# Dense block of a graph network: refills from the unfolded matrix after the last eviction, first row tiles loaded two tiles ahead

## The chip, the cores and the metric

The kernel runs on one core of a Trainium2 chip. The metric is the device time of one execution in microseconds (us); a lower time is better. Matmuls run on TensorE (PE), element work on VectorE (DVE), ScalarE (ACT) and GpSimd (POOL); transfers are issued by SyncE (SP), ACT and POOL, and are carried by 16 DMA engines.

## The reference

Four layers on 1250 nodes with 1024 features, each with a residual. The change touches the part from the first layer to the start of the third.

```
# layer 1: two graph layers (mean over neighbours), then the residual
h    = relu(x' @ W_self0 + mean(x') @ W_neigh0 + b0)           # x' = layernorm(x)
x1   = x + h @ W_self1 + mean(h) @ W_neigh1 + b1
# layer 2: a 1024 x 1024 matrix that is unfolded from two small tensor trains
W    = einsum('abcd,cefg->abefdg', G1, G2).reshape(512, 512)    # real and imaginary
x2   = x1 + layernorm(x1) @ [[Wr, Wi], [-Wi, Wr]].T + bias
# layer 3: h = layernorm(x2) @ W_att, attention over edges; layer 4: mixture of experts
```

## The kernel before, in words

The nodes are cut into T = 10 tiles of P = 125 rows. The block that the change touches is `dense_phase`, five stages one after the other on every engine, between about 326 us and 1147 us of the span: `self0` and `self1` (class `Aggregate`), `neigh1`, `ffn` and `att_h` (class `Project`), in the order self0, neigh1, self1, ffn, att_h. Each engine runs its own hand-written list of instructions; semaphores order them.

**Aggregate**, for each tile t on PE: `neighbours(t)`, 40 matmuls of the counts matrix of the tile (`counts`, one buffer, 125x1250) with all rows of the projected features `gh` and `gl`, whose last tile the stage before evicts; then `own(t)`, 48 matmuls of the tile's transposed rows (`xt`) with the stage's weights `wh` and `wl`. ACT scales the sums, POOL adds the bias and in self1 the residual rows (`x_own`), DVE adds both into `y`, and SP stores `y`. SP's list for a tile is: counts of t when `neighbours(t-1)` is done, `xt` of t when `own(t-1)` is done, `x_own` of t, and the store of tile t-1. All of these go through SP's one queue.

**Project**, for each tile on PE: `turn` (8 transposes of the tile's rows, in ffn of the normalized rows `xn`) and 48 matmuls ("products"). Rows are loaded by SP into two buffers `x[0]` and `x[1]`. The turn of the first tile lies in the middle of the last `own` of the Aggregate before; that of the second lies ahead of the last two weight slices of the first products; that of the third between the two halves of the second tile's products. In ffn DVE takes the statistics of a row tile when it has landed, POOL makes the factor, and DVE writes `xn`. POOL also adds the ffn bias row to the row tile (`bias_of`, semaphore `biased_ready`), and the load of tile 2 waits for the first of these adds, since it takes the buffer of tile 0.

**Weights.** A stage's matrix has eight slices k of 128 rows. A slice is loaded into one of four slots of `raw`, ACT converts it to `wh` (`convert`), DVE writes the rest to `wl` (`split`), and ACT then loads the slice four further on into that slot (`refill`). The refills of self1's slices 4 to 7 therefore load slices 0 to 3 of the ffn matrix, which POOL unfolds during neigh1 and writes to memory (`w_ffn`, semaphore `unfold_stored`). The unfolding uses the space of `x_own`, `mean`, `y` and `bias_row`, so self1's first `x_own` and its bias row also wait for `unfold_stored`. Between the conversions of slices 6 and 7 of self1 lies neigh1's last eviction (`scalar_tail`, then DVE's `vector_tail`), which the end of the first `neighbours` needs.

Of the kernel before, what the change touches and what calls it, by code (L numbers as in the profile page):

```python
# [11 lines left out]
T, K, H = N // P, D // 128, D // 2  # L12
# [16 lines left out]
class Map:  # L29


    def __init__(self, nc, at, name):
        self.nc, self.at, self.name = nc, at, name
# [10 lines left out]
def node_rows(x, t):  # L44

    return x[bass.ds(t * P, P), :]


def load_counts(eng, counts, counts_by_src, done, t):

    eng.dma_start(counts[:, :, :].bitcast(F32),
                  counts_by_src[bass.ds(t, 1), :, :, :].rearrange("o s k d -> (o s) k d")).then_inc(done, 16)


class Dense:


    SLOTS = 4

    def __init__(self, nc, ctx, weights, wh, wl, gh, gl, counts, scores):  # L60
        self.nc, self.weights = nc, weights
# [6 lines left out]
        local = Map(nc, RAW_AT, "dense")  # L68
        self.raw = local("raw", [128, self.SLOTS, D])
        self.unfold_at = local.at  # L70
# [28 lines left out]

        self.raw_loaded = [nc.alloc_semaphore(f"dense_raw_loaded{i}") for i in range(self.SLOTS)]  # L100
        self.made = nc.alloc_semaphore("dense_made")
        self.ident_ready = nc.alloc_semaphore("dense_ident_ready")

    def load_slice(self, eng, n):

        slot = n % self.SLOTS
        rows = self.weights[n // K][n % K * 128:(n % K + 1) * 128, :]
# [3 lines left out]
class WeightSlices:  # L111


    def __init__(self, nc, d, name, index, before):
        sem = lambda s: nc.alloc_semaphore(f"{name}_{s}")
        self.d, self.index, self.before = d, index, before
        self.high, self.low, self.used = sem("w_high"), sem("w_low"), sem("w_used")

    def convert(self, act, k):

        d, n = self.d, self.index * K + k
        act.wait_ge(d.raw_loaded[n % d.SLOTS], 16 * (n // d.SLOTS + 1))
        if self.before is not None and k < K - 1:
            act.wait_ge(self.before.used, k + 1)
        elif self.before is not None:

            act.wait_ge(self.before.last_used, 2 * T)
        act.activation(d.wh[:, k, :], d.raw[:, n % d.SLOTS, :], ACT.Copy).then_inc(self.high, 1)
        if k:
            self.refill(act, k - 1)  # L130

    def refill(self, act, k):

        n = self.index * K + k + self.d.SLOTS
        if n < len(self.d.weights) * K:
# [9 lines left out]
class Aggregate:  # L145
# [30 lines left out]
    def turned_free(self, eng):  # L176

        eng.wait_ge(self.mean_scaled, 2 * (T - 1))

    def sync(self, sp):  # L180
        d = self.d

        def loads_of(t, first):
            if not first:


                sp.wait_ge(self.agg_ready, 2 * t)
                load_counts(sp, d.counts, self.counts_by_src, self.counts_loaded, t)
                sp.wait_ge(self.own_ready, 2 * t)
            elif self.before is not None:  # L190
                for u in range(2):
                    sp.wait_ge(self.before.xt_stored[u], 16 * (T // 2))
                sp.wait_ge(self.before.acc_ready, 2 * T)
            sp.dma_start(d.xt[1][:, :, :, :].bitcast(F32),
                         self.xt_in[bass.ds(t, 1), :, :, :, :].rearrange("o p a k n -> (o p) a k n")).then_inc(self.xt_loaded, 16)
            if self.residual is not None:
                if not first:

                    sp.wait_ge(self.mean_ready, 2 * t)
                else:  # L200
                    sp.wait_ge(self.before.unfold_stored, 64 * (H // 128))
                sp.dma_start(d.x_own[:, :], node_rows(self.residual, t)).then_inc(self.x_loaded, 16)

        def store(t):
            sp.wait_ge(self.y_ready, 2 * t + 2)
            sp.dma_start(node_rows(self.out, t), d.y[:, :]).then_inc(self.y_stored, 16)

        loads_of(0, True)
        with sp.Fori(1, T - 1) as t:
            loads_of(t, False)  # L210
            store(t - 1)
        loads_of(T - 1, False)
        for t in range(2):
            self.after.load(sp, t, t, 0)
        store(T - 2)
        store(T - 1)

    def gpsimd(self, pool):
        d = self.d
# [33 lines left out]
    def scalar(self, act):  # L253
        d = self.d
        if self.before is None:
            for n in range(d.SLOTS):
                d.load_slice(act, n)
        for k in range(K - 1):
            if self.before is not None and k == K // 2 + 1:

                act.wait_ge(self.before.unfold_stored, 64 * (H // 128))
            self.w.convert(act, k)
        if self.before is not None:
            self.before.scalar_tail(act)
        self.w.convert(act, K - 1)
        if self.before is None:
            act.wait_ge(self.once, 32)
        self.w.refill(act, K - 1)

        def scale(t, u):  # L270

            act.wait_ge(self.y_ready, 2 * t)
            act.wait_ge(self.agg_ready, 2 * t + 2)
            for j in range(2):
                act.activation(d.mean[j][:, :], d.agg[u][j][0:P, :], ACT.Copy,  # L275
                               scale=d.dinv[:, bass.ds(t, 1)]).then_inc(self.mean_scaled, 1)

        with act.Fori(0, T // 2 - 1) as pair:
            for u in range(2):
                scale(pair * 2 + u, u)  # L280
        scale(T - 2, 0)
# [112 lines left out]
class Project:  # L394
# [60 lines left out]
    def load(self, sp, t, u, pair):  # L455

        if isinstance(t, int) and t < 2:
            if isinstance(self.before, Project):
                sp.wait_ge(self.before.turned_ready, T - 1 + t)
                sp.wait_ge(self.before.biased_ready, T - 1 + t)  # L460
                self.before.out_stored(sp, t)
            else:
                self.before.out_stored(sp, T - 3)
        else:
            sp.wait_ge(self.turned_ready, t - 1)
            if self.result == "residual":
                sp.wait_ge(self.biased_ready, t - 1)
            if isinstance(self.before, Project):
                self.before.out_stored(sp, (u, pair))
        sp.dma_start(self.d.x[u][:, :], node_rows(self.rows, t)).then_inc(self.x_loaded[u], 16)  # L470
# [6 lines left out]
    def sync(self, sp):  # L477

        def step(pair, u):
            self.load(sp, pair * 2 + (u + 2), u, pair + 1)  # L480
            if self.xt_out is not None:
                self.store_xt(sp, pair * 2 + u, u)

        if isinstance(self.before, Aggregate):

            self.before.out_stored(sp, T - 2)
            step(0, 0)
            step(0, 1)
            self.before.out_stored(sp, T - 1)
        else:  # L490
            step(0, 0)
            step(0, 1)
        if self.counts_ahead is not None:
            load_counts(sp, *self.counts_ahead, 0)
        with sp.Fori(1, T // 2 - 1) as pair:
            for u in range(2):
                step(pair, u)
        if isinstance(self.after, Project):
            for t in range(2):
                self.after.load(sp, t, t, 0)  # L500
        if self.xt_out is not None:
            for t in (T - 2, T - 1):
                self.store_xt(sp, t, t % 2)
# [1978 lines left out]
```

## Time and profile before

| what | value |
|---|---|
| time, median of 3 runs | 1806.14 us (1802.59 to 1808.28) |
| the profiled execution | 1803.21 us, its span 1801.5 us |
| mean granted TensorE clock | 0.947 of full |
| PE busy | 1584.1 us (88% of the span) |
| DVE, ACT, POOL busy | 760.9, 407.3, 438.8 us |
| PE busy from 326 to 536 us (self0) | 203.29 of 210 us |
| PE busy from 536 to 664 us (neigh1) | 126.32 of 128 us |
| PE busy from 664 to 870 us (self1) | 193.75 of 206 us |
| PE busy from 870 to 922 us (end of self1, start of ffn) | 36.88 of 52 us |
| PE busy from 922 to 1100 us (ffn, att_h) | 176.89 of 178 us |

Read it as follows: in this block PE is the engine with the most work, so its idle time is what can be won; the stretches of the table show where that lies. The span is the time from the first to the last instruction of the profiled execution.

### The profile page before, as it was taken

Reading aid. Unit: us, or ns where it says so; the run is one execution under the profiler, and the core shown is the slowest. Engines: PE = TensorE matmul, PEld = TensorE weight load, DVE = VectorE, ACT = ScalarE, POOL = GpSimd, SP = SyncE. Lnnn points to the kernel's source line nnn. Section 1 sums busy time; section 2 is a strip of 40 time slices with the busy share of each in tenths; the row PEclk is TensorE's granted clock in tenths of the full one; section 3 lists DMA queues with packets and bytes.
Section 4 is the critical chain, followed back from the end, with each engine's and each line's share of the span. In section 5 each row is a group of like instructions: output and inputs, shape, how many; then the busy total and the mean of one; then the engine's idle time right before and its main releaser. Section 6 shows DMA issues by size and latency. Waiting matters only on the chain. (4 is left out here: it accounts for less than half of the span.)

```text
span 1801.5 us, 24047 instructions
## 1 busy us (share of the span) xinstructions
PE 1584.1 (88%) x7651; PEld 1294.0 (72%) x7652; DVE 760.9 (42%) x1331; ACT 407.3 (23%) x635; POOL 438.8 (24%) x487
## 2 busy tenths in 40 slices
PE   1999999699999989999889999598983399979996
PEld 0676676577777867777668878477762299979995
DVE  7766664200023231000534565478775533353311
ACT  2112211200012121000200211123333044553421
POOL 5000000011114672223322100123333133342322
PEclk9999999899999999999989999799995599999998
DMA  3233332632236444333432310112224175786433
GB/s 122 98 104 95 113 98 81 228 111 101 107 137 232 186 165 146 144 128 131 172 126 86 117 53 31 63 59 109 109 101 151 65 223 147 206 238 190 93 70 81
DMA packets 62882, 226.00 MB, mean 125 GB/s; under 512 B 17403, under 2 KB 18171, under 8 KB 60663
## 3 DMA queue, kind: packets, MB, share of 16 engines
q1 hardware_dynamic: 44832, 159.43, 25.1%
q0 software_dynamic: 9888, 35.67, 8.2%
q10 hardware_dynamic: 8116, 30.29, 5.1%
q8 instruction: 28, 0.46, 0.1%
q14 instruction: 18, 0.15, 0.0%
HBM read 148.40 MB, written 76.98 MB: 125 GB/s over the span
## 5 line engine op out<-in xcount | busy, mean ns | idle before, releaser
L782 PE MATMUL dense_own<-wh,dense_xt 128*125 128x512 f32 x480 | 192.9, 402 | 2.9 <-issue 1.8
L784 PE MATMUL dense_own<-wh,dense_xt 128*125 128x512 f32 x480 | 190.3, 396 | 0.0
L783 PE MATMUL dense_own<-wl,dense_xt 128*125 128x512 f32 x480 | 189.7, 395 | 0.0
L338 PE MATMUL dense_agg<-gh,counts 125*125 125x512 f32 x400 | 160.9, 402 | 22.5 <-DVE gl L726 12.3
L300 DVE TENSOR_TENSOR dense_y<-dense_own,dense_mean 125x512 f32<-125x512 f32 x40 | 25.8, 686 | 326.5 <-PE dense_own L347 326.1
L339 PE MATMUL dense_agg<-gl,counts 125*125 125x512 f32 x400 | 159.7, 399 | 0.0
L1332 PE MATMUL neigh_counted<-graph_hot_src,graph_hot_dst 128*125 128x416 f16 (+1 forms) x612 | 123.2, 356 | 13.9 <-DVE graph_hot_src L1274 13.9
L345 PE MATMUL dense_own<-wh,dense_xt 128*125 128x512 f32 x320 | 127.3, 398 | 4.3 <-DVE wl L142 4.3
L347 PE MATMUL dense_own<-wh,dense_xt 128*125 128x512 f32 x320 | 127.0, 397 | 0.0
L346 PE MATMUL dense_own<-wl,dense_xt 128*125 128x512 f32 x320 | 126.4, 395 | 0.0
L1332 PEld LDWEIGHTS neigh_counted<-graph_hot_src,graph_hot_dst 128*125 128x125 f16 x612 | 76.4, 139 | 59.9 <-DVE graph_hot_src L1274 41.9
L1274 DVE TENSOR_SCALAR graph_hot_src<-graph_node,graph_src 128x1250 f16<-128x1250 f16 x204 | 117.3, 575 | 0.0
L782 PEld LDWEIGHTS dense_own<-wh,dense_xt 128*125 128x125 f32 x480 | 89.5, 186 | 25.0 <-issue 2.2
L338 PEld LDWEIGHTS dense_agg<-gh,counts 125*125 125x125 f32 x400 | 75.7, 189 | 42.9 <-DVE gl L726 12.7
L784 PEld LDWEIGHTS dense_own<-wh,dense_xt 128*125 128x125 f32 x480 | 89.4, 186 | 23.1
L783 PEld LDWEIGHTS dense_own<-wl,dense_xt 128*125 128x125 f32 x480 | 89.5, 186 | 21.6
L1716 PE MATMUL att_acc<-gh,att_ph 125*125 125x512 f32 x200 | 82.8, 414 | 14.0 <-DVE att_pl L1641 14.0
L275 ACT ACTIVATE dense_mean<-dense_agg,dense_dinv 125x512 f32<-125x512 f32 x36 | 22.8, 684 | 307.2 <-PE dense_agg L339 305.1
L339 PEld LDWEIGHTS dense_agg<-gl,counts 125*125 125x125 f32 x400 | 75.4, 188 | 19.2
L1272 DVE TENSOR_SCALAR graph_hot_dst<-graph_node,graph_dst 128x125 f16 (+1 forms) x204 | 59.9, 294 | 55.4 <-PE neigh_counted L1332 40.9
L1717 PE MATMUL att_acc<-gl,att_ph 125*125 125x512 f32 x200 | 81.2, 406 | 0.0
L1718 PE MATMUL att_acc<-gh,att_pl 125*125 125x512 f32 x200 | 80.7, 404 | 0.0
(306 smaller groups left out, 3273.0 us busy)
## 6 DMA issues: line engine op xcount, KB each, us to landing
dense_xt<-xt SPq DMA_DIRECT2D x20, 1000.0 KB, 5.0
expert_up_raw<-in_gate_up_t SPq DMA_DIRECT2D x16, 1056.0 KB, 5.1
counts<-counts_by_src SPq DMA_DIRECT2D x20, 610.4 KB
xt<-neigh_xt SPq DMA_DIRECT2D x10, 1000.0 KB, 10.2
xt<-dense_xt SPq DMA_DIRECT2D x10, 1000.0 KB, 8.8
dense_x<-x SPq DMA_DIRECT2D x20, 500.0 KB
dense_raw<-in_w_self ACTq DMA_DIRECT2D x16, 512.0 KB
expert_down_raw<-in_down_t SPq DMA_DIRECT2D x16, 512.0 KB, 6.4
```

What stands on the lines that cost most here:

```text
L338: pe.matmul(d.agg[u][j][0:P, :], d.counts[:, k, :], d.gh[0:P, k, cols], start=k == 0, stop=False)
L339: ins = pe.matmul(d.agg[u][j][0:P, :], d.counts[:, k, :], d.gl[0:P, k, cols], start=False, stop=k == T - 1)
L345: pe.matmul(d.own[u][j][0:P, :], xt[:, 0, k, :], d.wh[:, k, cols], start=k == 0, stop=False)
L346: pe.matmul(d.own[u][j][0:P, :], xt[:, 0, k, :], d.wl[:, k, cols], start=False, stop=False)
L347: return pe.matmul(d.own[u][j][0:P, :], xt[:, 1, k, :], d.wh[:, k, cols], start=False, stop=k == K - 1)
L782: pe.matmul(d.own[u][j][0:P, :], d.xt[u][:, 0, k, :], d.wh[:, k, cols], start=k == 0, stop=False)
L783: pe.matmul(d.own[u][j][0:P, :], d.xt[u][:, 0, k, :], d.wl[:, k, cols], start=False, stop=False)
L784: return pe.matmul(d.own[u][j][0:P, :], d.xt[u][:, 1, k, :], d.wh[:, k, cols], start=False, stop=k == K - 1)
L1274: dve.tensor_scalar(hot_src[h][:, :], graph.node[:, :], graph.src[:, bass.ds(c * TILES + h, 1)], None, ALU.is_equal).then_inc(hot_ready, 1)
L1332: mm = pe.matmul(counted[0:P, j, 0:n], hot_dst[h][:, :], hot_src[h][:, at:at + n], start=False, stop=False)
L1716: pe.matmul(acc[u][j][0:P, :], ph[u][:, k, :], gh[0:P, k, cols], start=k == 0, stop=False)
L1717: pe.matmul(acc[u][j][0:P, :], ph[u][:, k, :], gl[0:P, k, cols], start=False, stop=False)
```

## The change

Three edits to the dense block, none to a computation. (1) In self1, whose next stage reads the unfolded matrix (`next_unfolded`), ACT no longer waits for `unfold_stored` ahead of converting slice 5; the four refills from `w_ffn` and the wait stand together behind the conversion of slice 7. (2) In both Aggregates the loop of SP ends a tile earlier, and the loads of row tiles 0 and 1 of the next stage stand ahead of the loads of tile 8 instead of behind those of tile 9; they wait for the store of tile 6 instead of that of tile 7. (3) The load of row tile 2 stands ahead of the store of tile 9 instead of behind it.

```diff
-        if k:
+        if k and not (self.next_unfolded and k > K - d.SLOTS):
             self.refill(act, k - 1)
...
         loads_of(0, True)
-        with sp.Fori(1, T - 1) as t:
+        with sp.Fori(1, T - 2) as t:
             loads_of(t, False)
             store(t - 1)
-        loads_of(T - 1, False)
         for t in range(2):
             self.after.load(sp, t, t, 0)
-        store(T - 2)
-        store(T - 1)
+        for t in range(T - 2, T):
+            loads_of(t, False)
+            store(t - 1)
...
         for k in range(K - 1):
-            if self.before is not None and k == K // 2 + 1:
-
-                act.wait_ge(self.before.unfold_stored, 64 * (H // 128))
             self.w.convert(act, k)
...
-        self.w.refill(act, K - 1)
+        if self.w.next_unfolded:
+
+            act.wait_ge(self.before.unfold_stored, 64 * (H // 128))
+            for k in range(K - d.SLOTS, K):
+                self.w.refill(act, k)
+        else:
+            self.w.refill(act, K - 1)
...
-                self.before.out_stored(sp, T - 3)
+                self.before.out_stored(sp, T - 4)
...
             self.before.out_stored(sp, T - 2)
-            step(0, 0)
+            self.load(sp, 2, 0, 1)
+            self.before.store(sp, T - 1)
+            if self.xt_out is not None:
+                self.store_xt(sp, 0, 0)
             step(0, 1)
```

SP in self1 before, from behind its loop: loads of tile 9 (counts, xt, x_own), row tiles 0 and 1 of ffn (`dense_x_2298` and `dense_x_2299` are the buffers `x[0]` and `x[1]`), the stores of tiles 8 and 9 (`x<-dense_y`), row tiles 2 and 3.

```order
L51 DMA counts<-counts_by_src 125x1250 [waits self1_agg_ready]
L194 DMA dense_xt_2297<-xt 128x2000 [waits self1_own_ready]
L202 DMA dense_x_own<-in_x 125x1024 [waits self1_mean_ready]
L470 DMA dense_x_2298<-x 125x1024 [waits self1_y_stored]
L470 DMA dense_x_2299<-x 125x1024 [waits self1_y_stored]
L206 DMA x<-dense_y 125x1024 [waits self1_y_ready] x2
L470 DMA dense_x_2298<-x 125x1024 [waits ffn_biased_ready,ffn_turned_ready,self1_y_stored]
L470 DMA dense_x_2299<-x 125x1024 [waits ffn_biased_ready,ffn_turned_ready]
```

The same place now, from behind the shorter loop, with the loads and stores of tiles 8 and 9 written out.

```order
L477 DMA dense_x_2298<-x 125x1024 [waits self1_y_stored]
L477 DMA dense_x_2299<-x 125x1024 [waits self1_y_stored]
L51 DMA counts<-counts_by_src 125x1250 [waits self1_agg_ready]
L201 DMA dense_xt_2297<-xt 128x2000 [waits self1_own_ready]
L209 DMA dense_x_own<-in_x 125x1024 [waits self1_mean_ready]
L185 DMA x<-dense_y 125x1024 [waits self1_y_ready]
L51 DMA counts<-counts_by_src 125x1250 [waits self1_agg_ready]
L201 DMA dense_xt_2297<-xt 128x2000 [waits self1_own_ready]
L209 DMA dense_x_own<-in_x 125x1024 [waits self1_mean_ready]
L185 DMA x<-dense_y 125x1024 [waits self1_y_ready]
L477 DMA dense_x_2298<-x 125x1024 [waits ffn_biased_ready,ffn_turned_ready,self1_y_stored]
L185 DMA x<-dense_y 125x1024 [waits self1_y_ready]
```

Row tiles 0 and 1 moved from behind the loads of tile 9 to ahead of the counts of tile 8, and row tile 2 moved ahead of the last store, which now stands behind its waits. SP in self0 moves in the same way.

ACT at the start of self1 before, from the conversion of slice 4 (`wh<-dense_raw`) to the last refill; `gh<-dense_own` is neigh1's last eviction.

```order
L128 ACTIVATE wh<-dense_raw 128x1024 [waits neigh1_w_used,dense_raw_loaded0]
L108 DMA dense_raw<-in_w_self 128x1024 [waits self1_w_low]
L128 ACTIVATE wh<-dense_raw 128x1024 [waits neigh1_w_used,dense_raw_loaded1,neigh1_unfold_stored]
L108 DMA dense_raw<-w_ffn 128x1024 [waits self1_w_low]
L128 ACTIVATE wh<-dense_raw 128x1024 [waits neigh1_w_used,dense_raw_loaded2]
L108 DMA dense_raw<-w_ffn 128x1024 [waits self1_w_low]
L625 ACTIVATE gh<-dense_own 125x512 [waits neigh1_acc_ready] x2
L128 ACTIVATE wh<-dense_raw 128x1024 [waits neigh1_acc_ready,dense_raw_loaded3]
L108 DMA dense_raw<-w_ffn 128x1024 [waits self1_w_low] x2
```

The same place now.

```order
L131 ACTIVATE wh<-dense_raw 128x1024 [waits neigh1_w_used,dense_raw_loaded0]
L109 DMA dense_raw<-in_w_self 128x1024 [waits self1_w_low]
L131 ACTIVATE wh<-dense_raw 128x1024 [waits neigh1_w_used,dense_raw_loaded1]
L131 ACTIVATE wh<-dense_raw 128x1024 [waits neigh1_w_used,dense_raw_loaded2]
L635 ACTIVATE gh<-dense_own 125x512 [waits neigh1_acc_ready] x2
L131 ACTIVATE wh<-dense_raw 128x1024 [waits neigh1_acc_ready,dense_raw_loaded3]
L109 DMA dense_raw<-w_ffn 128x1024 [waits self1_w_low,neigh1_unfold_stored]
L109 DMA dense_raw<-w_ffn 128x1024 [waits self1_w_low] x3
```

The wait for `unfold_stored` moved from ahead of slice 5 to behind slice 7, with the four refills behind it.

## Rows read from the trace of the kernel before

**Rows 1.** PE's waits from 326 to 1146 us: total us, times, longest us.

```profile
PE dense_agg L773 <- DVE dense_ffn_xn L687: 13.3, 3, 8.1
PE dense_agg L338 <- DVE gl L726: 12.3, 1, 12.3
PE dense_own L782 <- issue: 1.8, 1, 1.8
PE dense_agg L773 <- DMA dense_x<-h: 1.7, 1, 1.7
```

**Rows 2.** Timeline of PE, start of self1: start, us, instruction [idle before].

```profile
679.96 0.79 PE L338 MATMUL dense_agg<-gh,counts 125*125 125x512 f32 x1 [12.25 <-DVE gl L726]
...
686.78 0.39 PE L345 MATMUL dense_own<-wh,dense_xt 128*125 128x512 f32 x1
...
697.94 0.40 PE L338 MATMUL dense_agg<-gh,counts 125*125 125x512 f32 x1
```

**Rows 3.** Timelines of ACT and DVE at the same place.

```profile
663.66 0.34 ACTq L108 DMA_DIRECT2D dense_raw<-in_w_self  x1
675.86 1.06 ACT L128 ACTIVATE wh<-dense_raw 128x1024 fp32r<-128x1024 f32 x1 [12.93 <-DMA w_ffn<-unfold_minus]
...
654.98 10.34 DVE L142 TENSOR_TENSOR wl<-dense_raw,wh 128x1024 fp32r<-128x1024 f32 x5 [1.14 <-ACT wh L128]
```

**Rows 4.** Timeline of SP's queue, the first load of self1 behind the unfolding.

```profile
675.85 0.30 SPq L202 DMA_DIRECT2D dense_x_own<-in_x  x1
```

**Rows 5.** Stretches of that start: busy times, PEclk, DMA share of 16 engines, GB/s.

```profile
677.00:687.00 10.00, 7.04 (x23) 5.57 (x24) 4.73 (x5) 2.89 (x4) 0.00 (x0) 0.68 0.94 267
687.00:690.00 3.00, 3.00 (x14) 2.41 (x13) 0.00 (x0) 1.27 (x2) 1.10 (x1) 1.00 0.32 128
```

**Rows 6.** Stretches of the same view inside tiles of self0 and self1.

```profile
822.00:826.00 4.00, 4.00 (x18) 3.17 (x18) 0.48 (x1) 0.00 (x0) 0.00 (x0) 1.00 0.78 278
...
834.00:839.00 5.00, 5.00 (x23) 4.01 (x22) 0.00 (x0) 0.00 (x0) 2.10 (x2) 1.00 0.31 130
...
484.00:489.00 5.00, 5.00 (x23) 3.98 (x22) 0.00 (x0) 0.00 (x0) 0.00 (x0) 1.00 0.29 115
```

**Rows 7.** The page's DMA issues: KB each, median us from issue to landing.

```profile
dense_xt<-xt SPq DMA_DIRECT2D x20, 1000.0 KB, 5.0
```

**Rows 8.** Timeline of SP's queue, tiles 6 to 8 of self0, then of self1.

```profile
481.50 0.29 SPq L206 DMA_DIRECT2D h<-dense_y  x1
489.42 0.26 SPq L51 DMA_DIRECT2D counts<-counts_by_src  x1
500.55 0.36 SPq L194 DMA_DIRECT2D dense_xt<-xt  x1
...
822.66 0.28 SPq L206 DMA_DIRECT2D x<-dense_y  x1
830.59 0.27 SPq L51 DMA_DIRECT2D counts<-counts_by_src  x1
841.73 0.36 SPq L194 DMA_DIRECT2D dense_xt<-xt  x1
```

**Rows 9.** Timeline of PE, turns of ffn's third and fourth tile.

```profile
916.75 1.93 PE L773 MATMUL dense_agg<-dense_ident,dense_ffn_xn 125*128 125x125 f32 x8 [8.07 <-DVE dense_ffn_xn L687]
...
931.43 0.81 PE L773 MATMUL dense_agg<-dense_ident,dense_ffn_xn 125*128 125x125 f32 x6
```

**Rows 10.** Timeline of DVE, statistics of ffn's first and third row tile.

```profile
874.56 1.29 DVE L671 BATCH_NORM_STATS2 dense_stats<-dense_x 125x6 f32<-125x512 f32 x2 [11.12 <-DMA dense_x<-x]
...
913.42 1.29 DVE L671 BATCH_NORM_STATS2 dense_stats<-dense_x 125x6 f32<-125x512 f32 x2 [10.70 <-DMA dense_x<-x]
```

**Rows 11.** Timeline of SP's queue, ffn's row tiles from the third on.

```profile
901.98 54.98 SPq L470 DMA_DIRECT2D dense_x<-x  x6
```

**Rows 12.** Timeline of POOL, the first bias add of ffn.

```profile
889.64 2.39 POOL L522 TENSOR_TENSOR dense_ffn_biased<-dense_x,dense_ffn_bias_row 125x1024 f32<-125x1024 f32 x1 [5.85 <-DMA dense_ffn_bias_row<-in_ffn_bias]
```

**Rows 13.** The stretch behind the wait of rows 9: busy times, PEclk, DMA share.

```profile
912.20:922.40 10.20, 5.65 (x18) 4.76 (x19) 6.16 (x13) 1.07 (x2) 3.26 (x4) 0.50 0.24 84
```

More of the change, by code:

```diff
@@ L58 @@
     SLOTS = 4
+    UNFOLDED = 3
     def __init__(self, nc, ctx, weights, wh, wl, gh, gl, counts, scores):
@@ L116, in __init__ @@
         self.d, self.index, self.before = d, index, before
+        self.next_unfolded = index + 1 == d.UNFOLDED
         self.high, self.low, self.used = sem("w_high"), sem("w_low"), sem("w_used")
@@ L178, in turned_free, with store @@
         eng.wait_ge(self.mean_scaled, 2 * (T - 1))
+    def store(self, sp, t):
+        sp.wait_ge(self.y_ready, 2 * t + 2)
+        sp.dma_start(node_rows(self.out, t), self.d.y[:, :]).then_inc(self.y_stored, 16)
     def sync(self, sp):
@@ L202, in loads_of @@
                 sp.dma_start(d.x_own[:, :], node_rows(self.residual, t)).then_inc(self.x_loaded, 16)
-        def store(t):
-            sp.wait_ge(self.y_ready, 2 * t + 2)
-            sp.dma_start(node_rows(self.out, t), d.y[:, :]).then_inc(self.y_stored, 16)
+        store = lambda t: self.store(sp, t)
         loads_of(0, True)
-        with sp.Fori(1, T - 1) as t:
+        with sp.Fori(1, T - 2) as t:
             loads_of(t, False)
             store(t - 1)
-        loads_of(T - 1, False)
         for t in range(2):
             self.after.load(sp, t, t, 0)
-        store(T - 2)
-        store(T - 1)
+        for t in range(T - 2, T):
+            loads_of(t, False)
+            store(t - 1)
     def gpsimd(self, pool):
```

## The prediction

> **What bounds the kernel now.** I read the page's busy times first, then PE's waits over the dense block, then the timelines around each wait. PE is the busiest engine, so what counts is where it idles there [rows 1]: 13.3 us in three waits for ffn's normalized rows and 1.8 us just between them (the one put down to "issue"), 12.3 us for neigh1's last eviction at the start of self1, and 1.7 us for a row tile at the start of neigh1. The change aims at all of these, 29 us together. Two of them also cost clock: behind the 12.25 us wait the 22 remaining matmuls of `neighbours(0)` take 6.8 us from 679.96 to 686.78 [rows 2], where 22 at the 0.2325 us of the next 48 (11.16 us to 697.94) would take 5.1: 1.7 us lost. Behind the 8.07 us wait PE works 5.65 us at a granted clock of 0.50, 1.2 GHz in place of 2.4: 2.8 us lost [rows 9, 13].
>
> The second thing to read is DMA. A transfer of 125 rows keeps a share of 0.32 of the engines busy, about five of sixteen, and moves 130 GB/s [rows 6]; with `x_own` and a store queued at once the share does not rise. So row tiles, counts, `x_own` and stores share five engines, one after the other. A row tile (125x1024 floats, 0.512 MB) takes 3.9 us there, counts (0.625 MB) 4.8.
>
> The Trainium skill ("DMA: Bandwidth & Descriptors", "Why a DMA increments its semaphore by 16 and not by 1") says why: a hardware-queue transfer uses the largest number of engines up to 16 that divides its outer dimensions, five for 125, and always the lowest-numbered ones. The share agrees. With five sixteenths of the 435 GB/s that the same page gives for all sixteen, the three loads of part 2 would take 0.6 us less than I count below.
>
> **Part 2, self0 and self1: loads two tiles ahead.** Row tiles 0 and 1 now stand ahead of the counts of tile 8 and wait for a store that was issued just before. What is late next is the counts. A handing-over price first: a 1000 KB load lands 5.0 us after issue [rows 7]; at 278 GB/s [rows 6] its bytes take 3.7, and since that stretch holds slower bytes too I take 1.6 us of overhead, 0.9 ahead of the first byte and 0.7 behind the last.
>
> In self1 the counts of tile 8 are the last bytes of their stretch, 834 to 839 [rows 6]; taking off 4.8 us, the store of tile 6 (issued at 822.66 [rows 8]) is through at 834.2 and seen at 834.9. Then two row tiles and the counts, 1.65 MB at 130 GB/s, 12.7 us: 834.9 + 0.9 + 12.7 + 0.7 = 849.2. PE needs the counts when `own(7)` ends, shortly ahead of the `xt` load at 841.73 [rows 8]: it waits 7.6 us. Below: without the wait on the store the queue is still full, 6.0. Above: 9. The clock adds 1.7 to 2.8; I take 2.2. **Self1: +9.8 us.**
>
> Self0 has no `x_own`, and its queue is empty by 489 [rows 6]. The same sum from 488.8 gives 503.8, against a need at 500.4 [rows 8]: 3.4 us, between 1.7 and 5. Whether the clock drops in so short a wait no row tells, 0 to 2.8; I take 1.2. **Self0: +4.6 us.** Behind both, `xt` and the store of tile 7 slip by as much and are wanted 9 us later than the counts, so they add nothing; without that cover `xt` would add 2.4 us.
>
> **Parts 2 and 3, start of ffn.** Before, DVE idles 11.12 us for row tile 0, which lands at 874.56 behind `xt` and `x_own` of tile 9, and 10.70 us for row tile 2, which lands at 913.42 [rows 10] because it was issued behind the last store, at 901.98 [rows 11]. With row tile 0 there early, its statistics lie beside `own(9)` of PE, the first turn and DVE's splits come some 5 us sooner, and the first three waits, 7.0 us together (13.3 + 1.8 less 8.07 [rows 1, 9]), go. PE then wants the third turn at 916.75 - 8.07 - 7.0 = 901.7 [rows 9]. Row tile 2 may be issued when the first bias add ends, 892.0 before [rows 12], some 3 to 5 us sooner now since POOL no longer waits for the first factor. With 7 us to land (5.0 for a load alone, 11.4 before) and the 3.3 us from 913.42 to 916.75, the turn is ready at 898 to 900; with 11.4 us it is 2 us late. So the 8.07 us go too, and the 2.8 of the clock: 13.3 + 1.8 + 2.8 = 17.9, between 15 and 17.9. I take **-17.4 us**. The last store now stands behind that load's wait, but only the fourth row tile waits for it, which has a tile (12 us) of cover.
>
> **Part 3, start of neigh1.** The same removes up to 1.7 us. But the unfolding starts with self0's last store, not with neigh1's work, so a PE that arrives earlier at self1 waits there longer (next part). **0 us**, between -1.7 and 0.
>
> **Part 1, start of self1.** ACT now goes on from its refill at 663.66 instead of 675.86 [rows 3]: slice 5, slice 6 when it has landed (about 667, an estimate from the 5 us to land), then the eviction near 669. DVE's splits at 2.07 us each [rows 3] bring PE's data to 670.6 instead of 679.96. That wins 9.3 us and, at full clock, 1.7 more: `own(0)` ends at 686.9 instead of 697.94. Late next is the counts load of tile 1. It stands on SP behind `x_own`, which still waits for `unfold_stored` until 675.85 [rows 4]. At that moment `x_own` and the bias row (0.512 MB each), five sixteenths of the four refills (0.655 of 2.1 MB) and now these counts (0.625) want the five engines: 2.30 MB, 17.7 us. The crowd shows: share 0.94 to 687, then 0.32, five engines, to 690 [rows 5], although the counts were issued only near 687. SP's queue holds the most and ends last: 675.85 + 0.9 + 17.7 + 0.7 = 695.2. PE waits from 686.9 to 695.2, and `neighbours(1)` starts 2.8 us sooner than before, less 2.2 for the clock. **-0.6 us**, between -11 (counts not late) and +2 (unfolding slowed by DVE working beside it). The four refills themselves come later and cost nothing: ffn converts them a whole stage later.
>
> **Sum.** 9.8 + 4.6 - 17.4 + 0 - 0.6 = -3.6 us: 1799.6 for the profiled execution of 1803.21, and 1802.5 against the median of 1806.14, which is 2.9 above it. That is 0.2%; about 0.3% (5.4 us) is what a measurement tells from no change.
>
> **Rivals.**
> - *The early loads are hidden* (no wait for counts in either Aggregate). Against it stand five busy engines and a queue in order; for it only PE's slack of 2 to 3 us behind the counts. -3.6 - 14.4: 1788. Chance 0.08.
> - *Tile 1's counts come in time at the start of self1*, if its queue gets more than its share there: PE goes on at 686.9, -11: 1792. Chance 0.07.
> - *The bias row's bytes run on other engines than the five.* Then the five carry 1.79 MB, 13.8 us, the counts land at 691.3, 3.9 us sooner: 1798.6. Against it: the five were then free by 686, and they are busy to 690 [rows 5]. Chance 0.10. The Trainium skill ("DMA: Bandwidth & Descriptors", the section named above) says that a transfer issued by GpSimd takes its engines from a cursor that moves round, so they need not be the lowest.
> - *Slower: row tile 2 is no earlier.* It waits for the first bias add, and the last store waits behind it. If the ffn bias row, issued by POOL into the same crowd, is late and the add ends near 899 instead of by 891, the 8.07 us and their 2.8 of clock stay: 1813.4. It decides at 891. For it: POOL already waited 5.85 us for that row [rows 12]. Chance 0.12.
> - *The early row tile 0 doesn't help*, because xn's space is free only when `neighbours(9)` ends and POOL's work beside DVE takes the rest: the first 7.0 us stay, 1809.5. Chance 0.10.
>
> **How the numbers follow.** The sum has 0.53; its own range, from the bounds above, is 1797 to 1808. A fifth of it lies below 1800.7. Faster by over 0.3%: 0.08 + 0.07 + 0.07 of the third rival's 0.10 + 0.10 of the sum's = 0.32. Slower: 0.12 and 0.01 from the sum, 0.13. The rest, 0.55, is the same. The range leaves out the first rival and the far side of the slower one: 1791 to 1811.
>
> **What would show it.** Right: PE waits of 3 and 8 us on L338 at tile 8 of self0 and self1, released by counts; a wait of about 8 us for counts at tile 1 of self1 in place of 12.25 at the eviction; no wait over 1 us at ffn's first three turns. Wrong: counts of tile 8 in time, a third turn that still waits, or a clock that falls more often than the waits explain.

## The result, and the profile after

The changed kernel takes 1810.31 us (median of 9 runs, 1808.62 to 1814.83) against 1805.04 us before (9 runs, 1802.59 to 1810.18): a ratio of 1.003 with a 95% interval of 1.0016 to 1.0043. It is slower by 0.3%, 5.3 us, where the prediction had 0.2% faster. The profiled execution takes 1810.31 us, its span is 1808.6 us, 7.1 more than before, and the mean granted clock is 0.944 (before 0.947).

PE's waits in the block, of the changed kernel (total us, times, longest us):

```profile
PE dense_agg L345 <- DMA counts<-counts_by_src: 25.4, 3, 10.7
...
PE dense_agg L345 <- DVE gl L736: 2.9, 1, 2.9
PE dense_own L792 <- DVE dense_xt L712: 1.8, 1, 1.8
PE dense_agg L783 <- DVE dense_ffn_xn L697: 0.6, 1, 0.6
```

Against [rows 1] the 13.3 us for `xn`, the 12.3 us for the eviction and the 1.7 us for neigh1's row tile are nearly gone, 24 us together, and 25.4 us of waits for counts stand in their place, of which there were none. (The lines between, waits for `dense_ident` and `wl` at the start of the block and one behind its end, are the same in both traces.) The timeline of PE in the changed kernel shows where: tile 8 of self0, the start of self1, its tile 1, its tile 8, and ffn's first three turns.

```profile
505.69 0.79 PE L345 MATMUL dense_agg<-gh,counts 125*125 125x512 f32 x1 [5.09 <-DMA counts<-counts_by_src]
...
676.13 0.50 PE L345 MATMUL dense_agg<-gh,counts 125*125 125x512 f32 x1 [2.91 <-DVE gl L736]
...
704.88 0.79 PE L345 MATMUL dense_agg<-gh,counts 125*125 125x512 f32 x1 [10.66 <-DMA counts<-counts_by_src]
...
861.07 0.79 PE L345 MATMUL dense_agg<-gh,counts 125*125 125x512 f32 x1 [9.70 <-DMA counts<-counts_by_src]
...
898.25 1.02 PE L783 MATMUL dense_agg<-dense_ident,dense_ffn_xn 125*128 125x125 f32 x8
...
913.83 1.07 PE L783 MATMUL dense_agg<-dense_ident,dense_ffn_xn 125*128 125x125 f32 x8 [0.64 <-DVE dense_ffn_xn L697]
923.07 1.02 PE L783 MATMUL dense_agg<-dense_ident,dense_ffn_xn 125*128 125x125 f32 x8
```

SP's queue in the changed kernel, at tile 8 of self0, the start and tile 8 of self1, and at ffn's third row tile:

```profile
489.62 0.66 SPq L477 DMA_DIRECT2D dense_x<-h  x2
490.33 0.34 SPq L51 DMA_DIRECT2D counts<-counts_by_src  x1
500.64 0.35 SPq L201 DMA_DIRECT2D dense_xt<-xt  x1
...
684.42 0.30 SPq L209 DMA_DIRECT2D dense_x_own<-in_x  x1
685.05 0.29 SPq L51 DMA_DIRECT2D counts<-counts_by_src  x1
694.38 0.37 SPq L201 DMA_DIRECT2D dense_xt<-xt  x1
...
844.46 0.66 SPq L477 DMA_DIRECT2D dense_x<-x  x2
845.16 0.34 SPq L51 DMA_DIRECT2D counts<-counts_by_src  x1
851.40 0.35 SPq L201 DMA_DIRECT2D dense_xt<-xt  x1
...
909.16 0.26 SPq L477 DMA_DIRECT2D dense_x<-x  x1
916.14 0.27 SPq L185 DMA_DIRECT2D x<-dense_y  x1
```

The counts of tile 8 go out 0.7 us behind the two row tiles and PE starts on them 15.4 and 15.9 us later (490.33 to 505.69, 845.16 to 861.07). Stretches of the same trace around tile 8 and tile 1 of self1 (busy times, then PEclk, DMA share, GB/s):

```profile
852.00:857.00 5.00, 0.00 (x0) 0.00 (x0) 0.79 (x2) 0.00 (x0) 0.00 (x0) 0.75 0.85 230
857.00:861.00 4.00, 0.00 (x0) 0.00 (x0) 0.00 (x0) 0.00 (x0) 0.00 (x0) 0.50 0.37 132
861.00:864.60 3.60, 3.53 (x8) 2.79 (x9) 0.00 (x0) 0.00 (x0) 0.00 (x0) 0.50 0.31 128
...
704.88:711.00 6.12, 6.12 (x14) 4.75 (x15) 0.00 (x0) 0.00 (x0) 0.00 (x0) 0.50 0.32 130
```

PE idles, the granted clock falls to 0.50, and PE works at half speed for 3.6 us and 6.1 us when it goes on, which costs 1.8 us and 3.1 us. The same after the 5.09 us wait of self0 costs 2.0 us: from 505.7 to 509.7 us the granted clock is 0.50.

How far the changed kernel lags, read at the same instruction of both traces (the counts load that SP issues when a `neighbours` is done; an eviction of neigh1; the first matmul of attention). "This part" is the lag added since the row above, "predicted" its term in the prediction:

| place | before | after | lag | this part | predicted |
|---|---|---|---|---|---|
| self0, counts of tile 9 | 509.75 | 517.15 | 7.4 | +7.1 | +4.6 |
| neigh1, its last `gl` ahead of self1's splits | 653.15 | 658.67 | 5.5 | -1.9 | 0 |
| self1, counts of tile 2 | 707.62 | 717.44 | 9.8 | +4.3 | -0.6 |
| self1, counts of tile 9 | 850.93 | 872.37 | 21.4 | +11.6 | +9.8 |
| attention, first matmul | 1147.99 | 1153.81 | 5.8 | -15.6 | -17.4 |

(The first row holds 0.25 us that the traces already differ by ahead of the block.) The parts sum to 5.5 us where the prediction had -3.6. The other 1.3 us of the span lie behind the block.

### The profile page after: what moved, and what is told of

It is laid out like the page before. It is cut to its first block and busy times, and to the rows that moved or that the text cites. A ratio compares the mean times of both kernels' runs of the same rounds, so it can differ in the third digit from the quotient of the medians.

```text
span 1808.6 us, 24026 instructions
## 1 busy us (share of the span) xinstructions
PE 1589.2 (88%) x7651; PEld 1297.3 (72%) x7652; DVE 760.2 (42%) x1331; ACT 407.3 (23%) x635; POOL 443.3 (25%) x487
## 5 line engine op out<-in xcount | busy, mean ns | idle before, releaser
L345 PE MATMUL dense_agg<-gh,counts 125*125 125x512 f32 x400 | 165.1, 413 | 38.7 <-DMA counts<-counts_by_src 25.4
```

The lines of the kernel that those rows point to most:

```text
L345: pe.matmul(d.agg[u][j][0:P, :], d.counts[:, k, :], d.gh[0:P, k, cols], start=k == 0, stop=False)
```

## The experiments

Their edits are to the changed kernel, or to the kernel before for the first three. A ratio is always to the kernel before.

### Each part alone

These three are timed beside the kernel before at 1804.5 us. Part 1 alone:

```diff
-        if k:
+        if k and not (self.next_unfolded and k > K - d.SLOTS):
             self.refill(act, k - 1)
...
-            if self.before is not None and k == K // 2 + 1:
-
-                act.wait_ge(self.before.unfold_stored, 64 * (H // 128))
...
-        self.w.refill(act, K - 1)
+        if self.w.next_unfolded:
+            act.wait_ge(self.before.unfold_stored, 64 * (H // 128))
+            for k in range(K - d.SLOTS, K):
+                self.w.refill(act, k)
+        else:
+            self.w.refill(act, K - 1)
```

> Part 1 alone on the kernel before. If the stall only moves (my theory: the counts of tile 1 stand behind x_own, which waits for the unfolding, and share five DMA engines with the bias row and the refills), PE's wait for the last eviction falls from 12.25 to about 3 us, a wait of 8 to 11 us for the counts of tile 1 takes its place, and the time changes by -3 to +3 us. If the eviction alone held PE (rival), no wait for counts is seen and the time falls by 9 to 11 us.

Measured: 1805.54 us, ratio 1.0003 (0.9984 to 1.0021). PE's waits at the start of self1 in this kernel:

```profile
PE dense_agg L341 <- DMA counts<-counts_by_src: 9.0, 1, 9.0
...
PE dense_agg L341 <- DVE gl L729: 0.6, 1, 0.6
```

The 12.3 us are gone and 9.0 us for counts have come: by itself the part is worth nothing that the times tell from 0, within 0.2% (some 4 us). (In this execution neigh1 itself ended 7 us later than before, its last `gl` at 660.36 in place of 653.15, so PE came later to the eviction and the 0.6 us is smaller than the 2.9 of the whole change. Part 1 does not touch neigh1: so much can one execution differ from another, and a lag read from a single trace is to be taken with that.)

Part 2 alone:

```diff
-        with sp.Fori(1, T - 1) as t:
+        with sp.Fori(1, T - 2) as t:
...
-        loads_of(T - 1, False)
         for t in range(2):
             self.after.load(sp, t, t, 0)
-        store(T - 2)
+        for t in range(T - 2, T):
+            loads_of(t, False)
+            store(t - 1)
         store(T - 1)
...
-                self.before.out_stored(sp, T - 3)
+                self.before.out_stored(sp, T - 4)
```

> Part 2 alone: row tiles 0 and 1 ahead of the counts of tile 8 in both Aggregates. Theory: waits for counts of about 5 us (self0) and 9.7 us (self1) with some 3.8 us of clock, +18.6; the first waits of ffn shrink from 7.0 to about 2 us, -5; the 8.07 us wait at the third turn stays, since row tile 2 still goes behind the last store. Together +12 to +15 us. Rival (the two loads are nearly free and the loss of the whole change comes from the start of self1 and of neigh1): -5 to +2 us.

Measured: 1816.17 us, ratio 1.0063 (1.0042 to 1.0085), 11.7 us slower, just under the 12 to 15 expected. PE's waits in this kernel:

```profile
PE dense_agg L339 <- DMA counts<-counts_by_src: 14.5, 2, 9.7
...
PE dense_agg L774 <- DVE dense_ffn_xn L688: 9.7, 2, 8.0
```

The two waits for counts (4.8 and 9.7 us) stand here without parts 1 and 3, and the third turn's 8.0 us stays: bringing row tiles 0 and 1 forward does not reach it.

Part 3 alone, with the last store taken out of the Aggregate's list:

```diff
-            step(0, 0)
+            self.load(sp, 2, 0, 1)
+            self.before.store_last()
+            if self.xt_out is not None:
+                self.store_xt(sp, 0, 0)
```

> Part 3 alone: row tile 2 ahead of the last store in both Aggregates. Theory: ffn's third turn no longer waits (-8.07 us and 2.8 us of clock), neigh1's third turn neither (-1.7); against it neigh1's weight slices share five engines with row tile 2, DVE's last add and with it the last store of self0 come about 4 us late, and so the unfolding, which PE waits for at the start of self1: +3 to +5 us there. Together -6 to -10 us. Rival (row tile 2 is as late as before because it waits for the first bias add): 0 to +5 us.

Measured: 1793.74 us, ratio 0.994 (0.9919 to 0.9961), 10.8 us faster.

```profile
PE dense_agg L338 <- DVE gl L729: 11.8, 1, 11.8
...
PE dense_agg L776 <- DVE dense_ffn_xn L690: 4.4, 2, 3.0
```

The third turn no longer waits (the 3.0 and 1.4 us are at the first and second), and the wait for neigh1's row tile is gone. The loss expected at the start of self1 did not come: self0's last store went out at 552.60 us in place of 548.00, but `x_own`, which waits for the unfolding, went out at 673.70 in place of 675.85.

```profile
552.60 0.28 SPq L206 DMA_DIRECT2D h<-dense_y  x1
...
673.70 0.30 SPq L202 DMA_DIRECT2D dense_x_own<-in_x  x1
```

So the one part that gains is the smallest edit; parts 1 and 2 bring 0 and +11.7. The three add up to about +2 us where the whole change lost 5.3; with intervals of 2 to 4 us either way on each, the two don't contradict each other.

### Why the counts of tile 8 are late

Rival to the full queue: SP itself, which waits for the store of tile 6 ahead of the row tiles. Here they wait for a store long done.

```diff
-                self.before.out_stored(sp, T - 4)
+                self.before.out_stored(sp, T - 6)
```

> The whole change, but row tiles 0 and 1 wait for the store of tile 4 instead of tile 6, so that SP doesn't stand at a store that it has just issued; they are still ahead of the counts of tile 8. Theory (bytes of one queue on five engines): the waits for counts of tile 8 stay, 3 to 4 us in self0 and 7 to 9 us in self1, the time is 1 to 4 us below that of the whole change. Rival (SP's wait delays the issue of the counts, the bytes don't matter): both waits fall below 2 us and the time is 12 to 16 us below that of the whole change.

Measured: 1805.65 us, ratio 1.0003 (0.9987 to 1.0019). The timeline of PE in this kernel, at tile 8 of self0 and of self1:

```profile
504.50 0.79 PE L345 MATMUL dense_agg<-gh,counts 125*125 125x512 f32 x1 [3.10 <-DMA counts<-counts_by_src]
...
856.71 0.79 PE L345 MATMUL dense_agg<-gh,counts 125*125 125x512 f32 x1 [7.37 <-DMA counts<-counts_by_src]
```

Three fifths and three quarters of the waits stay, so SP's wait is the smaller part of them. The kernel is 0.3% below the changed one, a little more than expected.

Next, row tiles 0 and 1 stand right behind the counts of tile 8 instead of ahead of them.

```diff
-        for t in range(2):
-            self.after.load(sp, t, t, 0)
...
                 load_counts(sp, d.counts, self.counts_by_src, self.counts_loaded, t)
+                if isinstance(t, int) and t == T - 2:
+                    for n in range(2):
+                        self.after.load(sp, n, n, 0)
```

> The whole change, but row tiles 0 and 1 go behind the counts of tile 8 instead of ahead of them. Theory (order in one queue): both waits for the counts of tile 8 vanish, at most 2 us appear at the xt load of tile 8 or the counts of tile 9, and the time is 16 to 22 us below that of the whole change, some 11 to 17 us below the kernel before. Rival (five engines that are simply overfull, in any order): waits of 5 us or more come back at xt of tile 8 or the counts of tile 9, and less than 10 us are won.

Measured: 1791.89 us, ratio 0.9921 (0.9891 to 0.9951).

```profile
PE dense_agg L346 <- DMA counts<-counts_by_src: 11.7, 2, 10.7
...
PE dense_own L353 <- DMA dense_xt<-xt: 0.4, 1, 0.4
```

No wait for counts at tile 8 of either stage; the 10.7 us are tile 1's, the other 1.0 us is at the counts of tile 9 of self1 and the 0.4 us at `xt` of tile 8, within the 2 us expected. With the run before, which left the order and took away SP's wait, the order in the queue is shown to be the main cause; with that order alone put right the change would have been a gain of 0.8%.

The waits were 1.7 and 2.1 us longer than predicted. In the changed kernel `xt` goes out while PE waits for counts, and the DMA share is 0.85 there, not the 0.32 of the counts alone. This kernel holds `xt` of tile 8, and what stands behind it, until the counts have landed.

```diff
                 load_counts(sp, d.counts, self.counts_by_src, self.counts_loaded, t)
+                if isinstance(t, int) and t == T - 2:
+                    sp.wait_ge(self.counts_loaded, 16 * t + 16)
```

> The whole change, but SP issues xt of tiles 8 and 9 only when the counts of that tile have landed. Theory for what my sum missed (xt, queued behind the late counts, takes its share of the five engines before the counts are through): the waits at tile 8 fall from 5.1 to about 3.5 us and from 9.7 to about 7.8 us, the time by 2 to 5 us against the whole change. Rival (xt doesn't touch the counts; the counts take longer for another reason): the waits stay within 0.5 us of 5.1 and 9.7.

(The edit holds tile 8 alone, not tile 9 as the expectation says.) Measured: 1806.65 us, ratio 1.0003 (0.9986 to 1.0019), 0.3% below the changed kernel. The timeline of PE, tile 8 of self0 and of self1:

```profile
503.96 0.79 PE L347 MATMUL dense_agg<-gh,counts 125*125 125x512 f32 x1 [3.84 <-DMA counts<-counts_by_src]
...
856.75 0.79 PE L347 MATMUL dense_agg<-gh,counts 125*125 125x512 f32 x1 [8.07 <-DMA counts<-counts_by_src]
```

3.84 and 8.07 us, against 3.4 and 7.6 predicted. What is issued behind the counts does slow them, by 1.3 and 1.6 us. It is more than the scatter of single executions: from the issue of the counts to PE's first matmul with them it is 14.1 and 14.3 us here, and 15.2 to 15.6 (self0) and 15.7 to 16.0 us (self1) in the four traces in which the row tiles go first behind the wait for tile 6's store and `xt` goes out as it comes (the changed kernel, part 2 alone, and the two kernels of the next part, counts of tile 1 ahead and splits held). Since a store, and in self1 `x_own`, are held back too, this does not say which of these transfers it is; of them only `xt` moves faster than five engines' 130 GB/s (1000 KB land in 5.0 us [rows 7]).

### The start of self1

Counts of tile 1 go ahead of `x_own` of tile 0, and ACT issues the four refills one per tile, from tile 2 on.

```diff
+            if first:
+                sp.wait_ge(self.agg_ready, 2)
+                load_counts(sp, d.counts, self.counts_by_src, self.counts_loaded, 1)
             if self.residual is not None:
...
+                if 2 <= t < 2 + d.SLOTS:
+                    self.w.refill(act, K - d.SLOTS + t - 2)
...
```

The counts of tile 1 and the four refills are taken out of their old places, and the loops of SP and ACT are written out as far as that needs.

> The whole change, but in self1 the counts of tile 1 are issued ahead of x_own of tile 0 and so don't wait for the unfolding, and ACT issues the four refills one per tile from tile 2 on. Theory: the wait of 10.7 us at tile 1 falls below 3 us, the 3 us of clock behind it go, and the time is 9 to 14 us below that of the whole change. Rival (x_own and the bias row, still behind the unfolding, hold the first sums and through y the later tiles): the wait moves to tile 2, and less than 4 us are won.

Measured: 1802.67 us, ratio 0.998 (0.9965 to 0.9994), 7.6 us below the changed kernel by the medians, 0.5% by the ratios. The gain is at or under the low end of what was expected, and the rival was right in kind: tile 1 waits no more, but tile 2 does, as the timeline of PE shows.

```profile
719.94 0.79 PE L355 MATMUL dense_agg<-gh,counts 125*125 125x512 f32 x1 [4.60 <-DMA counts<-counts_by_src]
```

`x_own` of tile 0 lands late, so `x_own` of tile 1 and the store of tile 0 go out only at 703.00 and 703.73, right ahead of the counts of tile 2 (704.36): 1.0 MB for five engines. The wait went from 10.7 to 4.6 us and one tile on.

`x_own` itself went out later than predicted. In the changed kernel it left at 684.42, 3.1 us behind the sum. The suspect is DVE, whose splits of slices 5 and 6 now run beside POOL's last unfolding steps. This kernel is the whole change, but DVE holds these splits until the unfolding is stored.

```diff
         for k in range(K - 1):
+            if self.w.next_unfolded and k == K // 2 + 1:
+                dve.wait_ge(self.before.unfold_stored, 64 * (H // 128))
             self.w.split(dve, k)
```

> The whole change, but DVE holds its splits of self1's slices 5 to 7 until the unfolding is stored, so that ACT converts slice 5 early and DVE does not work beside POOL. In the changed kernel the last unfolding steps took 2.12 and 1.59 us (before 1.27 and 0.72) and the last writes landed 4.52 us after issue (before 2.75), and SP issued x_own of tile 0 at 684.42 us. If DVE beside POOL slows the steps, and also the landing, the last steps go back to about 1.3 and 0.7 us, the landing to about 2.8, and x_own goes out near 681 us. If the landing is slow for another reason (the raw slices loading beside it), x_own goes out near 682.7. If DVE has nothing to do with it, 684.4. In all cases PE waits some 8 to 12 us for the eviction again and at most 2 us for counts of tile 1; the time is then 1 to 4 us below the changed kernel's, 1806 to 1809 us: the start of self1 gains nothing from part 1.

Measured: 1803.95 us, ratio 0.9991 (0.9976 to 1.0005). The last unfolding iteration on POOL before, its first step and the issue behind its stored result:

```profile
648.14 1.93 POOL L589 TENSOR_TENSOR unfold_terms<-unfold_first,unfold_second 128x1024 f32<-128x1024 f32 x1 [4.37 <-DMA w_ffn<-unfold_minus]
...
676.12 0.54 POOL L222 DMA_DIRECT2D dense_bias_row<-in_bias  x1 [2.75 <-DMA w_ffn<-unfold_minus]
```

The timeline of POOL in the changed kernel, over the same iteration:

```profile
653.23 1.94 POOL L599 TENSOR_TENSOR unfold_terms<-unfold_first,unfold_second 128x1024 f32<-128x1024 f32 x1 [2.62 <-DMA w_ffn<-unfold_minus]
...
672.27 2.12 POOL L602 TENSOR_TENSOR unfold_terms<-unfold_terms 128x512 f32<-128x512 f32 x1
674.47 1.59 POOL L603 TENSOR_TENSOR unfold_w<-unfold_terms 128x256 f32<-128x256 f32 x1
...
684.68 0.54 POOL L226 DMA_DIRECT2D dense_bias_row<-in_bias  x1 [4.52 <-DMA w_ffn<-unfold_minus]
```

And in the kernel that holds the splits:

```profile
655.43 1.93 POOL L601 TENSOR_TENSOR unfold_terms<-unfold_first,unfold_second 128x1024 f32<-128x1024 f32 x1 [2.63 <-DMA w_ffn<-unfold_minus]
...
674.48 1.29 POOL L604 TENSOR_TENSOR unfold_terms<-unfold_terms 128x512 f32<-128x512 f32 x1
675.85 0.72 POOL L605 TENSOR_TENSOR unfold_w<-unfold_terms 128x256 f32<-128x256 f32 x1
...
683.41 0.54 POOL L226 DMA_DIRECT2D dense_bias_row<-in_bias  x1 [2.73 <-DMA w_ffn<-unfold_minus]
```

The steps and the landing go back to 1.29, 0.72 and 2.73 us. The iteration takes 28.0 us in place of 31.5, as long as before; `x_own` goes out only 1.3 us earlier, 683.14 us, not near 681, because this execution's iteration began 2.2 us later. The other traces agree: the iteration takes 28.0 us in all five in which the splits of slices 5 to 7 wait for the unfolding (before, parts 2 and 3 alone, this one, the last kernel below), and 30.9 to 33.0 us in all seven in which they don't. In the changed kernel the last raw slice had landed before these writes were issued (its conversion starts at 677.59, the first write goes out at 677.84), so the raw loads that the expectation names do not explain its late landing. PE's wait for the eviction in the kernel that holds the splits:

```profile
PE dense_agg L347 <- DVE gl L738: 10.7, 1, 10.7
```

Tile 1 does not wait, and the kernel is 0.4% faster than the changed one, some 6 us where 1 to 4 were expected. In these surroundings part 1 costs more than it brings.

### A version that beats both

The loads spread out: the edits of the kernel with counts ahead, row tile 0 behind the counts of tile 9, row tile 1 behind `x_own` of tile 9, row tile 2 ahead of the last store. The diff is against the kernel with counts ahead.

```diff
-        with sp.Fori(2, T - 2) as t:
-            loads_of(t, False)
-            store(t - 1)
-        for t in range(2):
-            self.after.load(sp, t, t, 0)
-        for t in range(T - 2, T):
+        with sp.Fori(2, T - 1) as t:
             loads_of(t, False)
             store(t - 1)
+        loads_of(T - 1, False)
+        self.after.load(sp, 1, 1, 0)
+        store(T - 2)
...
                     load_counts(sp, d.counts, self.counts_by_src, self.counts_loaded, t)
+                if isinstance(t, int) and t == T - 1:
+                    self.after.load(sp, 0, 0, 0)
```

> All of it put where the queue has room: counts of tile 1 ahead of x_own and refills one per tile as in the run before, row tile 0 behind the counts of tile 9, row tile 1 behind x_own of tile 9, row tile 2 ahead of the last store. Theory: no wait for counts above 3 us, the three turns of ffn wait less than 4 us together, and the time is 20 to 30 us below the kernel before (1775 to 1785 us). Rival (row tile 0 still lands too late for the first turn, or the waits move on): 5 to 15 us below.

Measured: 1781.09 us, ratio 0.9866 (0.9843 to 0.989), 25 us faster than the 1806.27 us before beside it. PE's waits in the block:

```profile
PE dense_agg L355 <- DMA counts<-counts_by_src: 3.5, 1, 3.5
PE dense_agg L355 <- DVE gl L746: 3.0, 1, 3.0
PE dense_own L802 <- DVE dense_xt L722: 1.8, 1, 1.8
PE dense_agg L793 <- DVE dense_ffn_xn L707: 1.6, 1, 1.6
```

The last kernel is this one with the wait for the unfolding back ahead of slice 5 (two lines in ACT's list, as they stood before).

> The version with the loads spread out (1781.09 us), with the wait for the unfolding back ahead of slice 5 in ACT's list. If part 1 is worth something once the counts of tile 1 go ahead of x_own, the wait of about 12 us at the eviction comes back, and the time rises by 5 to 11 us, to 1786 to 1792 (9 us of the wait and 1.7 us of clock, less the 3.5 us wait for counts of tile 2, which may go). Rival: the time at the start of self1 is set by the unfolding either way, and the time stays within 3 us of 1781.

Measured: 1788.05 us, ratio 0.9897 (0.9879 to 0.9915).

```profile
PE dense_agg L357 <- DVE gl L748: 12.0, 1, 12.0
...
PE dense_agg L357 <- DMA counts<-counts_by_src: 0.6, 1, 0.6
```

The wait for the eviction is back and the counts of tile 2 are nearly in time, as expected. So part 1 is worth some 7 us by the medians, 0.3% by the ratios (whose intervals overlap by 0.1%), once the counts are not behind the crowd that it sets off, and nothing, or less, while they are.

## Why the prediction was wrong, point by point

The mechanisms stood where the prediction put them. The forecast failed by the sizes of three terms, all too small on the side of the loss, and its sign with them: the sum was -3.6, the terms came to +5.5. Tile 8 of self0, tile 8 of self1 and the start of self1 missed by 2.5, 1.8 and 4.9 us; the two other terms missed by 1.8 and -1.9 us, which cancel.

- **Tile 8 (part 2).** Right in kind: waits for counts on PE in both Aggregates, of 5.09 and 9.70 us, with the clock at half behind both. The terms were 2.5 and 1.8 us too small. The failed step is "then two row tiles and the counts, 1.65 MB at 130 GB/s": it gave the counts the five engines for themselves to the end. SP issued the row tiles where the sum has it (844.46 us, against 834.9 and a lag of 9.8), so the miss lies behind their issue. With the transfers behind them held, the sum is within 0.5 us of both waits. In self0 0.8 us more is clock, 2.0 us where I had put 1.2 between 0 and 2.8.
- **The start of self1 (parts 1 and 3).** Right in kind: the eviction's wait becomes one for counts of tile 1. The term was -0.6 and came to +4.3. Counted from neigh1's lag of 5.5 us, `x_own` went out 3.1 us later than the sum had it, the counts took 1.1 us longer from there, and the clock 0.8 us more; these make 5.0. The failed step is the bound, "+2 (unfolding slowed by DVE working beside it)", and its being left out of the value: this slowing is 3.5 us, 1.7 in two steps and 1.8 in the landing, and holding the splits took both away. The prediction used the splits' 2.07 us of [rows 3], which is their time beside POOL, and didn't ask what POOL paid for it. The 1.1 us may be `xt` of tile 1 again, issued at 694.38 into the crowd; no run here shows it.
- **The start of ffn (parts 2 and 3).** Right: the 8.07 us went, and 4.6 of the 7.0 us of the first three waits; the third turn started at 923.07, where 901.7 and the lag have it. The first bias add ended at 909.1; by [rows 12] and the lag it was due at 892.0 + 21.4 = 913.4, so it came 4.3 us sooner, within the 3 to 5 forecast. Row tile 2 was issued right behind it, at 909.16, where [rows 11] and the lag give 923.4. The term was -17.4, taken from a full 17.9, and came to -15.6, since 1.8 us for `dense_xt` and 0.6 us for `xn` stayed. The last store, now behind that load, went out at 916.14 and no wait of PE in ffn follows from it.
- **The start of neigh1 (part 3).** The 1.7 us were won and kept, against a 0 that rested on a later start of the unfolding. Its start did come later, but part 3 alone shows `x_own` going out earlier all the same, by 2.2 us: the iterations wait less for their writes (the first three 5.8, 2.6 and 2.7 us in place of 7.8, 5.9 and 4.4). Why is open.
- **The rivals.** "The early loads are hidden" and "tile 1's counts in time" fell with the two traces. "The bias row on other engines" would have had the counts 15.5 us behind `x_own`; they took 20.5. "Row tile 2 no earlier" and "row tile 0 doesn't help" fell with ffn's turns. What happened was neither of the two slower rivals but the sum's own terms at their unfavourable ends or beyond them: the waits of 5.09 and 9.70 us passed the bounds of 5 and 9, the +4.3 at the start of self1 that of +2. The unfavourable ends alone, 5 + 2.8 in self0, 9 + 2.8 in self1, 2 at its start, and -15 in ffn, make +6.6, some 1813 by the median, yet the sum's own range stopped at 1808 and left one chance in a hundred to slower.

## What to carry to other kernels

A load brought forward in an ordered queue is paid for by what stands behind it: work out when the next load in the queue is needed and how much slack it has, and put the early load behind that one, not ahead (here the same two loads behind the counts instead of ahead made the kernel some 18 us faster). Where a wait is removed, look for the load that the same event sets off and that the engine then reaches sooner; here the removed 12 us came back as 10.7, and as 4.6 a tile further on when that load was moved too. When several terms have bounds and each was set near its favourable end, add up the unfavourable ends as well: they can come together.

## What the runs showed of the hardware

- DVE's splits and POOL's adds slow each other. A POOL step of 1.29 us takes 2.12 beside a split, one of 0.72 takes 1.59, and a write issued by POOL lands in 4.52 us in place of 2.73; a split takes about 2.07 us beside POOL and 1.22 alone. The Trainium skill ("SBUF — State Buffer", "SBUF: two separate sides") says that DVE and GpSimd share one pair of ports under an exclusive lock, taken by a DVE operation with two SBUF inputs against a GpSimd one that reads SBUF, and that the loser waits for the whole instruction. The trace agrees in that each loses time to the other; but each step is longer by 0.83 to 0.87 us, less than a whole split, and why the landing is later no run here shows.
- Counts on five engines reached PE 14.1 and 14.3 us after issue with the transfers behind them on the same queue held, and 15.2 to 16.0 us after it otherwise, so a place ahead in the queue is not the engines for oneself.
